# A four-layer attention kernel: two quads of heads share the rows of one tile, and another opening

### What is the reference?

```python
# x: (4, 16, 16, 256) f32; gn = group normalisation, 32 groups of 8 channels, statistics over (h, w, channels of the group)
x = x + L0(gn(x))   # 8 heads of 16; tokens are channels (256), bias from a table of relative positions
x = x + L1(gn(x))   # 16 heads of 16, 256 tokens, rotary embedding, softmax(q k^T / 4) v, then @ w_out + b_out
x = x + L2(gn(x))   # 16 heads of 16, chunks of 64 tokens that see themselves and the chunk before, then @ w_out.T
x = x + L3(gn(x))   # axial attention over rows and over columns, one head of 256, q/k/v/out projections with biases
return x

# L0, core of it
xi  = einsum('bcft,hc->bhft', x, w_in); qk = einsum('bct,dc->bdt', xr, w_qk)
sim = (einsum('bhnd,bhmd->bhnm', q, k) + rel_bias[buckets]) * scale
out = einsum('bhnm,bhmd->bhnd', softmax(sim), v)
out = einsum('bhft,ch->bcft', out, w_out)
```

### What does the change do?

- **Shared rows.** GpSimd's scaling writes each quad into one half of `o_pair`, 16 of every 32 columns, and one turn back serves two quads. The unused rows are gone, the weights of the output projection hold two quads in 128 rows, and their zeros need not be set. In layers 1 and 2 the projection contracts twice instead of four times for each half of the channels, in layer 0 once instead of twice.
- **Group sums.** For layer 0 VectorE adds the 8 channels of each group, of x and of its square, and TensorE averages 64 columns in place of 512.
- **Constants.** GpSimd sets its constants ahead of its first item; the ones of the k rows are set as f32 words that hold two bf16, for stacks 1 and 2 by VectorE. `w_in_big` is made by GpSimd, the bias rows are copied by ScalarE.
- **DMAs.** The k rows of unit 0 are started from ScalarE's queue. The bias tables are loaded in one DMA of 384 columns, and read at a shift of 128 for the second tile. Loads of weights are items of the order, at times of their own.
- **Order.** All times, lags and places of idle instructions are new: 653 of them in place of 734, and 40 more before the first item.

The new tables of times, lags and idle instructions, and waits that only follow from the rest, are left out here.

```diff
@@ -198,7 +197,9 @@
             out.append(("exp", u, j))
         if j >= LAG and (j - LAG + 1) % per_quad == 0:
             quad = (j - LAG) // per_quad
-            out += [("values", u, quad), ("normalise", u, quad), ("turn_back", u, quad)]
+            out += [("values", u, quad), ("normalise", u, quad)]
+            if quad % 2:
+                out.append(("turn_back", u, quad // 2))
     return out
 
 
...
+BIAS_COLS = C + P
+TWO_ONES = 1.0019378662109375
+FIRST_FILLS = 40
...
-        w_out_rep = sb("w_out_rep", [P, 2, IMG])
+        w_out_rep = sb("w_out_rep", [P, IMG])
         w_in_big = sb("w_in_big", [P, TT, 8, D])
-        w_out_big = sb("w_out_big", [P, 2, IMG, D])
+        w_out_big = sb("w_out_big", [P, IMG, D])
...
-        bias_table = bias_kq[:].rearrange("p h t n -> p (h t n)")[:, 0:16 * C].rearrange("p (h t n) -> p h t n", h=8, t=2)
-        bias_qk = sb("bias_qk", [P, 8, 2, C], BF16)
+        bias_table = bias_kq[:].rearrange("p h t n -> p (h t n)")[:, 0:8 * BIAS_COLS].rearrange("p (h n) -> p h n", h=8)
+        bias_qk_store = sb("bias_qk_store", [P, 8, 2, C], BF16)
+        bias_qk = bias_qk_store[:].rearrange("p h t n -> p (h t n)")[:, 0:8 * BIAS_COLS]\
+            .rearrange("p (h n) -> p h n", h=8)
...
+        o_pair = [sb(f"o_pair{i}", [P, TOK // QROWS, 2, D]) for i in range(2)]
+        o_ch = [sb(f"o_ch{i}", [P, CT, TOK]) for i in range(2)]
...
+        def both_tiles(table, j):
+
+            head = table[:, j, 0:C]
+            return bass.AP(head.tensor, head.offset, [head.ap[0], [P, TT], [1, C]])
...
+            sp.dma_start(delta[:], delta_d).then_inc(l0_loaded, 16)
+            load_x(1)
+            for dst, src in ((w_qk_sb[:], w_qk), (ident[:], ident_d)):
+                sp.dma_start(dst, src).then_inc(qk_loaded, 16)
+            for b in range(2, NB):
                 load_x(b)
-            for quad in range(2):
...
+            sp.wait_ge(misc_free[MISC_AT[("bias_rows", 0)] % MISC_BANKS], released(("bias_rows", 0)))
             sp.dma_start(bias_dram.ap(), bias_f[:, 0, :]).then_inc(bias_stored, 16)
             sp.wait_ge(bias_stored, 16 * 2)
-            for t in range(2):
-                sp.dma_start(bias_qk[:, :, t, :], bass.AP(bias_bf_dram, t * P, [[1, P], [2 * C, 8], [1, C]]))\
-                  .then_inc(bias_qk_loaded, 16)
-
-            def load_bias_table():
-                for t in range(2):
-                    sp.dma_start(bias_table[:, :, t, :], bass.AP(bias_dram, t * P, [[1, P], [2 * C, 8], [1, C]]))\
-                      .then_inc(bias_table_loaded, 16)
+            sp.dma_start(bias_qk, bass.AP(bias_bf_dram, 0, [[1, P], [2 * C, 8], [1, BIAS_COLS]])).then_inc(bias_qk_loaded, 16)
...
             def by_quad(dst, w):
 
-                return tuple((dst[g * QROWS:g * QROWS + D], bass.AP(w.tensor, g * D * C, [[C, D], [QUAD * D * C, 16 // QUAD], [1, C]]))
-                             for g in range(QUAD))
+                return tuple((dst[g * QROWS:(g + 1) * QROWS, m, :],
+                              bass.AP(w.tensor, (2 * m * QUAD + g) * D * C, [[QUAD * D * C, 2], [C, D], [1, C]]))
+                             for m in range(CT) for g in range(QUAD))
...
-            later = [(l1_loaded, ((group_mean[:], group_mean_d), (rope[:], rope_d), (w1_sb[:], tiles(w1)), *by_quad(w1_out_sb, w1_out), (col_bias[:, 0, :], b1_out))),
...
+            def load(what):
+
+                if what == "bias_table":
+                    sp.dma_start(bias_table, bass.AP(bias_dram, 0, [[1, P], [2 * C, 8], [1, BIAS_COLS]]))\
+                      .then_inc(bias_table_loaded, 16)
+                if what == "w_out0":
+                    for g in range(QUAD):
+                        src = bass.AP(w_out0.tensor, g * IMG, [[QUAD * IMG, 2], [0, D], [1, IMG]])
+                        sp.dma_start(w_out_rep[g * QROWS:(g + 1) * QROWS], src).then_inc(w_out_loaded, 16)
+                if what == "l1":
+                    for dst, src in ((group_mean[:], group_mean_d), (rope[:], rope_d), (w1_sb[:], tiles(w1))):
+                        sp.dma_start(dst, src).then_inc(l1_loaded, 16)
+                if what == "l1_out":
+                    for dst, src in (*by_quad(w1_out_sb, w1_out), (col_bias[:, 0, :], b1_out)):
+                        sp.dma_start(dst, src).then_inc(l1_out_loaded, 16)
...
-                    for side in ((0, 1) if layer_of(u) == 0 else (item[2],)):
+                    for side in ((0,) if u == 0 else (0, 1) if layer_of(u) == 0 else (item[2],)):
...
-            first = [(ones_mean[:], 1.0 / (TOK * GROUP)), (minus_half[:], -0.5), (lift[:], LIFT)]
-            for_stack = [[(k_st[i][KROWS:KROWS + MROWS, :, :], 1.0), (v_sb[i][:, :, :, D:QROWS], 1.0)]
-                         for i in range(NSTACK)]
-            for_stack[NSTACK - 1] += [(w1_out_sb[:], 0.0), (w2_out_sb[:], 0.0), (block_rows[:], 0.0), (block_rows[:, 0, 0:CHUNK], OFF_BLOCK),
-                                      (block_rows[:, 1, CHUNK:P], 1.0)]
+            k_ones = k_st[0][KROWS:KROWS + MROWS, :, :].rearrange("p h n -> p (h n)").bitcast(F32)
+            constants = [(ones_mean[:], 1.0 / (TOK * GROUP)), (minus_half[:], -0.5), (lift[:], LIFT), (k_ones, TWO_ONES)]
+            constants += [(v_sb[i][:, :, :, D:QROWS], 1.0) for i in range(NSTACK)]
+            constants += [(block_rows[:], 0.0), (block_rows[:, 0, 0:CHUNK], OFF_BLOCK), (block_rows[:, 1, CHUNK:P], 1.0)]
...
-                    if la == 0 and b + 1 < NSTACK:
-                        pool.wait_ge(rstd_done, n_rstd[item])
-                        fill(for_stack[b + 1], 3 + 2 * (b + 1))
+                    if u == 0:
+                        pool.wait_ge(l0_loaded, 16 * 3)
+                        for t in range(TT):
+                            pool.tensor_tensor(w_in_big[:, t], w_in_rep[:, t, :].unsqueeze(2).broadcast_to([P, 8, D]),
+                                               delta[:].unsqueeze(1).broadcast_to([P, 8, D]), ALU.mult)\
+                                .then_inc(big_done, 1)
...
                     pool.wait_ge(inv_done, n)
-                    pool.tensor_tensor(token[:, :, 0:D], token[:, :, 0:D], inv[:].broadcast_to([P, TOK // QROWS, D]),
-                                       ALU.mult).then_inc(o_scaled, 1)
+                    if n > 4:
+                        pool.wait_ge(o_ch_done, (n - 3) // 2)
+                    pool.tensor_tensor(o_pair[(n - 1) // 2 % 2][:, :, (n - 1) % 2, :], token[:, :, 0:D],
+                                       inv[:].broadcast_to([P, TOK // QROWS, D]), ALU.mult).then_inc(o_scaled, 1)
...
+            def k_rows(part):
+
+                for j, one in enumerate(KBLOCKS):
+                    if one == part:
+                        act.dma_start(k_st[0][j:KROWS:len(KBLOCKS), 0:8, :], (high, mid, low)[part][:, 1, 0:1, :])\
+                           .then_inc(stack_loaded[1], 16)
...
+                if kind == "bias_rows":
+                    act.wait_ge(misc_ready, misc_filled(item))
+                    copy(bias_f[:, 0, :] if item[1] == 0 else bias_bf, bank[0:8, :])\
+                        .then_inc(misc_free[MISC_AT[item] % MISC_BANKS], 1)
...
+                        act.wait_ge(high_done, 1)
+                        k_rows(0)
...
             def set_up_out():
 
-                dve.wait_ge(w_out_loaded, 16 * 3)
-                for quad in range(2):
-                    v.tensor_tensor(w_out_big[:, quad], w_out_rep[:, quad, :].unsqueeze(2).broadcast_to([P, IMG, D]),
-                                    delta_out[:].unsqueeze(1).broadcast_to([P, IMG, D]), ALU.mult).then_inc(big_done, 1)
+                dve.wait_ge(w_out_loaded, 16 * 4)
+                v.tensor_tensor(w_out_big[:], w_out_rep[:].unsqueeze(2).broadcast_to([P, IMG, D]),
+                                delta[:].unsqueeze(1).broadcast_to([P, IMG, D]), ALU.mult).then_inc(big_done, 1)
 
             v.memset(idle_bf[:], 0.0).then_inc(idle_ready, 1)
+            for i in range(1, NSTACK):
+                v.memset(k_st[i][KROWS:KROWS + MROWS, :, :], 1.0).then_inc(k_ones_done, 1)
             for item in order_of("vector"):
+                if item[0] == "load":
+                    continue
                 kind, u = item[0], item[1]
                 la, b = layer_of(u), image_of(u)
                 group_stat, var_eps, rstd = group_stats[b], vars_eps[b], rstds[b]
                 bank = misc_bank(item) if item in MISC_AT else None
-                if kind == "bias_rows":
-                    way = item[1]
-                    dve.wait_ge(misc_ready, misc_filled(item))
-                    if way == 0:
-                        v.tensor_copy(bias_f[:, 0, :], bank[0:8, :]).then_inc(bank_free(item), 1)
-                    else:
-                        v.tensor_copy(bias_bf, bank[0:8, :]).then_inc(bank_free(item), 1)
-                    dve.wait_ge(bank_free(item), released(item))
+                if kind == "gn_stats" and la == 0:
+                    sums = group_sums[b % 2]
+                    if b >= 2:
```

(134 more changed lines are left out.)

189 lines of the change are left out of this document (83 added, 106 removed), and 102 rows, old and new, of the table TIMES.

### What did one profiled run look like?

The page is one execution under the profiler, slowest core; times in us unless marked ns, Lnnn a source line. Parts: engine busy times, 40 slices in busy tenths (PEclk is TensorE's granted clock), DMA queues, the critical chain, the costliest instruction groups (busy, mean ns, idle before and its releaser), DMA issues.

```text
span 335.1 us, 8355 instructions
## 1 busy us (share of the span) xinstructions
PE 307.1 (92%) x3219; PEld 245.8 (73%) x3228; DVE 217.5 (65%) x492; ACT 153.5 (46%) x277; POOL 112.4 (34%) x214
## 2 busy tenths in 40 slices
PE   5794988998999989999989999999999999999995
PEld 1573776775878757777776776778877889888885
DVE  1541757878798956956878865767486645845522
ACT  2131134353643476477284568647535653525120
POOL 5493111126730680591591332415232300201000
PEclk9997899999999999999999999999999999999999
DMA  4523977413420150042051372504462001101221
GB/s 145 152 64 102 323 123 176 112 38 79 125 65 4 28 162 3 3 127 65 4 147 43 82 223 79 159 4 114 111 177 48 4 32 53 46 0 33 83 75 63
DMA packets 34751, 29.14 MB, mean 87 GB/s; under 512 B 4680, under 2 KB 33264, under 8 KB 34712
## 3 DMA queue, kind: packets, MB, share of 16 engines
q1 hardware_dynamic: 34344, 28.44, 31.1%
q10 hardware_dynamic: 368, 0.16, 0.2%
HBM read 9.48 MB, written 2.12 MB: 35 GB/s over the span
## 4 chain that ended last, share of the span: by engine, by line
PE 67%; POOL 11%; DVE 6%; DMA 6%; issue 5%; SPq 2%; ACT 1%; ACTq 0%; POOLq 0%; DVEq 0%
PE m_ps L1261 11%; PE m_ps L1381 7%; PE o_ps L1360 6%; PE o_ps L1207 6%; PE t_ps L1327 5%; PE m_ps L1268 5%; PE s_ps L1289 5%; DMA q_st<-max_t 4%; PE m_ps L1394 3%; PE s_ps L1298 2%; PE m_ps L1420 2%; POOL swapped L822 2%; POOL k_st L749 2%; PE m_ps L1373 2%; PE m_ps L1411 2%
## 5 line engine op out<-in xcount | busy, mean ns | idle before, releaser
L925 ACT ACTIVATE prob<-t_ps,lift 128x512 f32<-128x512 f32 x128 | 83.3, 684 | 50.8 <-DVE t_ps L1090 20.4
L1082 DVE TENSOR_REDUCE neg_max<-s_ps 128x2 f32<-128x512 f32 x96 | 62.3, 680 | 19.7 <-PE s_ps L1289 19.4
L1207 PE MATMUL o_ps<-idle_bf 128*128 128x104 bf16 x734 | 55.7, 211 | 0.0
L1207 PEld LDWEIGHTS o_ps<-idle_bf 128*128 128x128 bf16 x734 | 45.4, 99 | 7.4 <-issue 2.1
L1261 PE MATMUL m_ps<-xn,w_sb 128*128 128x256 f32 x192 | 45.9, 383 | 0.8 <-issue 0.8
L1289 PE MATMUL s_ps<-k_st,q_st 96*128 96x256 bf16 x192 | 35.6, 277 | 7.2 <-issue 7.0
L1261 PEld LDWEIGHTS m_ps<-xn,w_sb 128*128 128x128 f32 x192 | 34.8, 190 | 5.3 <-issue 0.9
L1327 PE MATMUL t_ps<-q_st,k_st 98*128 98x256 bf16 x192 | 34.3, 273 | 1.9 <-DMA q_st<-max_t 1.8
L1360 PE MATMUL o_ps<-prob,v_sb 128*32 128x256 f32 (+2 forms) x768 | 35.6, 312 | 0.2
L1381 PE MATMUL m_ps<-o_ch,w_out_sb 128*128 128x256 f32 x128 | 29.4, 383 | 0.0
L816 POOL TENSOR_TENSOR o_turned<-o_turned,inv_sum 128x128 f32<-128x128 f32 x40 | 16.0, 402 | 35.4 <-DVE inv_sum L1099 34.7
(11 more groups left out here) (114 smaller groups left out, 475.7 us busy)
## 6 DMA issues: line engine op xcount, KB each, us to landing
q_st<-high SPq DMA_DIRECT2D x24, 128.0 KB, 2.4
k_st<-high SPq DMA_DIRECT2D x24, 128.0 KB, 2.4
w_sb<-in_w SPq DMA_DIRECT2D x3, 768.0 KB, 5.3
bias_kq<-bias_dram SPq DMA_DIRECT2D x2, 1024.0 KB, 7.7
q_st<-mid SPq DMA_DIRECT2D x16, 128.0 KB, 2.4
k_st<-mid SPq DMA_DIRECT2D x16, 128.0 KB, 2.4
x_in<-in_x SPq DMA_DIRECT2D x4, 256.0 KB, 3.1
bias_qk<-bias_bf_dram SPq DMA_DIRECT2D x2, 512.0 KB, 4.6
```

The source lines that it names most:

```text
L925: nc.scalar.activation(prob[(n - 1) % NPROB][:], t_ps[(n - 1) % 2][:, :], ACT.Exp, scale=SCALE, bias=lift[:]).then_inc(exp_done, 1)
L1082: v.tensor_reduce(out=neg_max[turn_of(u) % 2][:, :, j], in_=s_ps[(n - 1) % 2][:, :].rearrange("p (q k) -> p q k", q=2), axis=AX.X, op=ALU. ...
L1207: mm(o_ps[(quad - 1) % 2][:, 512 - FILL_COLS:512], idle_bf[:], idle_bf[:, 0:FILL_COLS], start=False, stop=True, skip_group_check=True)
```

### How fast was the old version?

| | before |
|---|---|
| median of three runs | 336.05 us |
| profiled execution, its own time | 336.85 us |
| its span | 335.1 us |
| TensorE matmul busy | 307.1 us (92%), 3,219 instructions |
| VectorE busy | 217.5 us (65%) |
| ScalarE busy | 153.5 us (46%) |
| GpSimd busy | 112.4 us (34%) |
| mean granted clock of TensorE | 0.99 |

### Did it help?

Change in run time: -6.8%.

The kernel took **312.93 us** (median of four executions, 312.84 to 313.15) against 335.69 us for the kernel before beside it: a ratio of 0.9323, 95% interval 0.9306 to 0.9341, or 22.8 us less. The profiled execution took 313.15 us, its span is 311.3 us.

The account below looks back on a forecast made before the run. TensorE was taken to bound the kernel, busy 307.1 of 335.1 us, with GpSimd holding the opening. Savings of 22.9 us plus 4 us made 27 us; less 3 us for returning waits gave 312 us, range 303 to 321 us.

Parts of the forecast that it names:

- The projection's work, 17.3 us: Output projection: half its instructions go, 13.8 us in layers 1 and 2 and 3.5 us in layer 0, all TensorE chain time.
- the 3 us set aside for waits that return: Taken off the sum: waits for VectorE and GpSimd, as layer 1's projection waits on rotary work and splits; 3 us.
- The statistics of layer 0, 5.6 us: Layer 0: averaging 64 columns in place of 512 saves TensorE 1.4 us per image, 5.6 us over four images.
- The opening, 6 us, of which 4 were counted apart: Opening: first scores some 6 us sooner; about 2 us already counted as the first statistics, 4 us added.
- the second queue: Opening: k's DMAs on a second queue, with early constants, bring the first scores some 6 us sooner.
- The idle instructions, counted as nothing: Whole kernel: idle instructions go from 734 to 693 at about 50 ns each; they fill waits, so nothing is counted.
- Counted: 24 us less: Whole kernel: 22.9 us of TensorE work plus 4 us of opening, less 3 us for waits that return.
- The rival, 340 us by a new order that fits worse: Whole kernel: TensorE waits on stacks and maxima more than it saves, 340 us; chance of slower by over 0.3%: 0.03.

### Why was the prediction right in sum, and where its terms were not?

The prediction was 312 us, the time 312.93 us. The sum came out; several of its terms did not, and they cancelled. That it came out this close is in part luck.

**The main cause.** The kernel became 22.8 us faster because TensorE, which bounds it, lost half of its output projection, and because the order of the work and the places of the idle instructions are new and let that count. With the projection's work put back into the kernel after, it took 327.38 us, 14.5 us more and 8.2 us less than the kernel before. With the shared rows alone in the kernel before, in its old order, it took 327.67 us, only 6.8 us less than the kernel before, by the ratio to the 335.10 us beside it. With all of the new code but the old tables of times, lags and idle instructions it took 330.14 us. The shared rows alone make a third of the gain, and the new code with the old tables a fifth; it is the two together that make 22.8 us. Which items of the new order do it was not taken apart, but for the idle instructions below.

**The projection's work, 17.3 us: right in mechanism, 14.5 us in size.** All of the removed work was counted as time of the bounding engine. Busy times agree: 29.4 + 8.3 us became 15.5 + 4.9 us, which is 17.3 us. At the end 14.5 us of it count, so the 3 us set aside for waits that return were the right size for this term; that they return at the rotary work and splits of layer 1, as was predicted, no run shows. What the prediction did not see is that this holds in the new order only. In the old one the shared rows gave 6.8 us, of which 1.9 us came from zeros that GpSimd no longer sets in the opening. There TensorE's share of the chain fell from 67% to 50%, and GpSimd's rose from 11% to 17%, VectorE's from 6% to 9%, that of SyncE's queue from 2% to 7% and time without a recorded wait from 5% to 10%.

**The statistics of layer 0, 5.6 us: the wrong sign.** The change lets VectorE add the channels of each group, so that TensorE averages 64 columns instead of 512. The step that failed read the shorter averaging matmuls as time that TensorE gives back, because they stand on the chain. With the statistics back on TensorE at 512 columns the kernel took 308.19 us, 4.3 us less than with the group sums, though TensorE had 7.8 us more statistics to do. In the opening TensorE had hardly anything else to do: from 8 to 16 us it was busy 2.17 us in the kernel after and 6.76 us with the old statistics. The lost activity also cost clock: the granted clock was 0.50 (1.2 of 2.4 GHz) from 8 to 24 us in the kernel after and was recorded as 1.00 with the old statistics, and the first projection took 2.04 us and 1.10 us. The first product of q and k came 2.2 us sooner with the old statistics, and 1.9 us of that is the pace of the projections. What makes the other 2 us of the 4.3 us stays open. The Trainium skill, "TensorE: Matmul & The Clock Gate", under "What's actually happening", says that the array is throttled by default and that activity releases it; the traces agree: the same four matmuls took 2.04 us behind a stretch in which TensorE was busy 2.17 of 8 us, and 1.10 us behind one in which it was busy 6.76 of 8 us.

**The opening, 6 us, of which 4 were counted apart: 2.3 us came.** GpSimd's constants were to go ahead of its first item and k's DMAs to a second queue. GpSimd did let go of the low part of unit 0 (layer 0 of the first image), the last of the three bf16 parts of q and k: it started at 24.80 us instead of 26.29 us, right behind the middle part. The step failed because the parts ahead of it came later: the middle part 4.5 us later, at 24.11 us. Of that 2.0 us are the projections at half pace (2.04 us against 1.10 us for the first), 1.9 us go by on ScalarE, which now starts the DMAs of k's high part itself (2.27 us for three) and then copies v before it makes the middle part, and 0.6 us are a later start of the first projection. So the second queue, which was counted as a gain only, had a price on the engine that serves it: its starts of k's six DMAs stand with 4.3 us in the chain that ended last, while from the low part to the first product only 0.8 us were gained (4.70 us in place of 5.50 us). What k's DMAs on another queue would give was not run. The first projection could have been earlier, but two memsets of 3.47 us each had been moved onto VectorE ahead of the first group sums, which waited until 9.61 us for squares that were done at 4.34 us. The diff showed both moves, and the prediction priced only the engines that were relieved. With these two memsets on GpSimd as f32 words, 3.66 us for both, the first projection started at 12.23 us instead of 16.09 us, the first product of q and k came at 26.33 us instead of 29.50 us, and the kernel took 309.03 us, 3.6 us less. The page "VectorE: DVE Perf Modes" of the Trainium skill, under "Zero memsets can be issued as uint32 (trn2)", says that a memset takes one cycle per element whatever its type. The rows agree, for ones and on GpSimd too: the same bytes took 3.51 us as 4,096 bf16 and 1.80 us as 2,048 f32 per partition.

**The idle instructions, counted as nothing: 7.6 us.** The prediction said that they fill waits and that 734 or 693 of them are the same. With the idle instructions of the kernel before in the new order, 734 of them at their old places, the kernel took 320.04 us. The 81 more of them are worth at most 3.7 us at 46 ns each; the rest goes with their places. They do not only fill waits: the first product of q and k came 1.7 us later, and 1.2 us of that is time in which TensorE went without a pause through 25 idle instructions that the new table does not have there. The other 5.9 us lie behind it, and that it is the same there was not shown. This term was left out of the sum; it came in the kernel's favour, and by luck it nearly covered the two terms above that came out against it.

**The balance.** Counted: 24 us less. Measured, each against the kernel after: the projection 14.5 us for it, the new idle counts 7.6 us for it, the group sums 4.3 us and VectorE's memsets 3.6 us against it; that is 14.2 us of the 22.8 us. These do not add up exactly, as they were taken one at a time and the group sums and the memsets delay the same stretch. The remainder is the order of the other items and the rest of the opening, which were not taken apart. The old order, with its idle instructions, costs the new code 9.1 us up to the first product of q and k and 11.1 us behind it, in a profiled execution that took 3.2 us more than the median.

**The rival, 340 us by a new order that fits worse,** was the right thing to look at with the wrong sign. Without the new order and its idle instructions the new code took 18.2 us more, which is more than any term of the sum.

### What carries over to other kernels?

Work taken from the bounding engine is worth its busy time only while that engine still ends the waits; here, in a statically ordered kernel, it gave less than half of it until the order and the padding were new. So search them again, and time the code and the order apart, with the old work put back into the new order and the new code put into the old one. Before work is moved off a busy engine, look at that stretch and not at the engine's share of the span: here TensorE was 92% busy over the whole, and from 8 to 16 us it was busy 5.99 us in the kernel before, nearly all of it with these statistics, and 2.17 us once they were short. Where a diff relieves one engine in the opening, price what it puts ahead of the next instruction of the engine that takes over; the DMAs that an engine starts count too, here 2.27 us for three.

### What was not expected of the hardware?

The recorded granted clock and the pace of the matmuls can differ. With the idle counts of the kernel before in the new order, the windows say 1.00 from 8 to 24 us:

```profile
8.00:16.00 8.00, 2.48 (x9) 1.85 (x8) 6.49 (x13) 1.85 (x3) 1.29 (x3) 1.00 0.69 227
16.00:24.00 8.00, 7.24 (x25) 5.80 (x26) 5.39 (x13) 1.15 (x3) 0.91 (x1) 1.00 0.45 150
```

yet its timeline has the first projection at half pace, with the same duration as in the kernel after, where 0.50 was recorded:

```profile
16.09 2.04 PE L1294 MATMUL m_ps<-xn,w_in_big 128*128 128x256 f32 x4 [0.61 <-issue]
```

The four executions of the kernel after also recorded mean clocks of 0.961 to 0.988 for times of 312.84 to 313.15 us. The duration of a known instruction, 1.10 or 2.04 us for these four, is the better witness. The Trainium skill, "TensorE: Matmul & The Clock Gate", under "Seeing it yourself", warns that the recorded clock events on trn2 have been seen to be unreliable; these rows agree.
